# Two-block transformer kernel: the first input rows in two transfers, high parts of the split norms from PSUM, the first tile's statistics ahead of the context

## The diff under test

The first 256 rows come in two transfers, `x0` and `x0b`, of 128 KB each, one tile of 128 rows each, and the statistics of a tile wait for its own transfer. VectorE takes the statistics of the first tile ahead of those of the context. For the split norms, `lt` (out of PSUM into `full_t`) and `lh` (the cast) are replaced by `hi` and `whole`, which both read PSUM and apply gain and bias, one writing `hi_t` and the other `full_t`; for `b1` ScalarE does both halves of both, for `a3` and `b3` it does the first half and VectorE the second. `ll` waits for both and frees the banks. The lists of all engines are ordered anew; the diff shows parts of those of ScalarE and VectorE. The hunks left out feed the durations and dependences of the plan.

```diff
--- before.py
+++ after.py
@@ -105,7 +105,7 @@

 NP = 8

-FIRST = ("x0", "vec", "ctx", "q", "k0", "v0", "x1", "proj", "w1", "w2", "rows", "w1_0", "w1_1", "w1_3", "w1_2",
+FIRST = ("x0", "x0b", "vec", "ctx", "q", "k0", "v0", "x1", "proj", "w1", "w2", "rows", "w1_0", "w1_1", "w1_3", "w1_2",
          "w1_4", "w1_5", "w1_6")


@@ -113,7 +113,10 @@
 HOMES = [[("kv", 0), ("kv", 1), ("kv", 2), ("kv", 3), ("q", 0), ("q", 1), ("proj", 0), ("proj", 1)][n % REUSED]
          for n in range(len(ROUNDS))]

-BY_ACT = ["lt:b1", "out2:xa"]
+BY_ACT = ["out2:xa"]
+
+HIGH_BY = {"a3": (ACT_, DVE_), "b1": (ACT_, ACT_), "b3": (ACT_, DVE_)}
+WHOLE_BY = {"a3": (ACT_, DVE_), "b1": (ACT_, ACT_), "b3": (ACT_, DVE_)}

 LZ_BY_ACT = []

...
@@ -349,14 +352,18 @@
                 ([(DVE_, f"ll:{n}:{last_c}:0", b)] if split else []), behind=following(POOL_, f"lb:{n}:{{}}"))
             st = f"lt:{n}:{c}"
             add(PE, st, b, F * len(tiles) * TR, [zs[c]], claim=pair(st, b))
-            both = halves(st, b, act_us(w, 2), dve_us(w) + 0.12, [(PE, st, b), loaded["vec"]])
             if split:
-                if f"lt:{n}" in BY_ACT:
-                    add(ACT_, f"lh:{n}:{c}", b, act_us(2 * w) + 0.045, both, behind=following(ACT_, f"lh:{n}:{{}}"))
-                else:
-                    add(DVE_, f"lh:{n}:{c}", b, dve_us(w, True), both, behind=following(DVE_, f"lh:{n}:{{}}"))
-                    add(ACT_, f"lh:{n}:{c}", b, act_us(w) + 0.045, both, behind=following(ACT_, f"lh:{n}:{{}}"))
-                both = [add(DVE_, f"ll:{n}:{c}:{f}", b, dve_us(w), [(half_of(f"lt:{n}", f), f"lh:{n}:{c}", b)]) for f in (1, 0)]
+                us = {ACT_: act_us(w, 2), DVE_: dve_us(w) + 0.12}
+                both = []
+                for f in range(F):
+                    kinds = (("hi", HIGH_BY[n][f]), ("whole", WHOLE_BY[n][f]))
+                    parts_ = []
+                    for kind, e in kinds[::-1] if f else kinds:
+                        parts_.append(add(e, f"{kind}:{n}:{c}:{f}", b, us[e], [(PE, st, b), loaded["vec"]] +
+                                          (parts_ if e != kinds[kind == "hi"][1] else [])))
+                    both.append(add(DVE_, f"ll:{n}:{c}:{f}", b, dve_us(w), parts_, free=pair(st, b)))
+            else:
+                both = halves(st, b, act_us(w, 2), dve_us(w) + 0.12, [(PE, st, b), loaded["vec"]])
             low.append(both)
         return low

...
@@ -573,68 +580,69 @@
 SEQUENCE = {
 ...
     ACT_: """
-        exp:xa:0:1:0' exp:xa:1:0:0' out2:xa:0 exp:xa:1:1:0' val:xa:0:0' val:xa:1:0' out2:xa:0' lt:a3:0 lh:a3:0
-        table:gelu mlp0:0 mlp0:3 hhi:0 hhi:3 mlp0:1 hhi:1 mlp0:2 lt:a3:0' lh:a3:0' mlp0:4 mlp0:5 hhi:4 hhi:5 hhi:2
...
-        hhi:6' mlp0:7' mlp0:4' hhi:4' hhi:7' lt:b1:0 level:0 ctx:xb lh:b1:0 level:1 q:sa:0 k:sa:0 k:sa:1 stk:q:0
-        stk:k:0 stk:q:1 level:2 stk:k:1 q:sa:1 lt:b1:0' lh:b1:0' stk:q:2 stk:k:2 level:3 stk:q:3 k:sa:0' level:4
-        stk:k:3 level:5 stk:k:0' stk:k:1' level:6 k:sa:1' table:exp v:sa v:sa' stk:k:3' stk:k:2' level:7 exp:sa:0:0
...
-        level:19 table:tanh lt:b3:0 lt:b3:1 lh:b3:0 lh:b3:1 mlp1:0 mlp1:2 mlp1:3 hid:0 mlp1:1 hid:2 hid:3 mlp1:4 hid:1
+        exp:xa:0:1:0' exp:xa:1:1:0' out2:xa:0 whi:5 val:xa:1:0' val:xa:0:0' whi:0 out2:xa:0' hi:a3:0:0 whole:a3:0:0
+        table:gelu mlp0:1 hhi:1 mlp0:7 mlp0:2 mlp0:0 hhi:0 mlp0:6 hhi:7 hhi:2 mlp0:5 whole:a3:0:0' hi:a3:0:0' hhi:5
...
+        hhi:4' mlp0:7' mlp0:6' hhi:6' mlp0:5' hhi:7' hhi:5' level:0 whole:b1:0:0 hi:b1:0:1 hi:b1:0:0 whole:b1:0:1
+        level:1 level:2 q:sa:0 k:sa:0 k:sa:1 stk:q:0 stk:k:0 stk:k:1 stk:q:1 q:sa:1 hi:b1:0:1' hi:b1:0:0'
+        whole:b1:0:0' whole:b1:0:1' stk:q:2 stk:k:2 stk:q:3 level:3 level:4 stk:k:3 k:sa:0' table:exp stk:k:0'
+        stk:k:1' level:5 level:6 k:sa:1' v:sa' v:sa level:7 stk:k:3' stk:k:2' exp:sa:0:0 exp:sa:0:1 exp:sa:0:2
...
+        exp:xb:1:1 val:xb:0:1 val:xb:1:1 out2:xb:0 level:16 out2:xb:1 level:17 level:18 table:tanh level:19 hi:b3:0:0
+        hi:b3:1:0 whole:b3:0:0 whole:b3:1:0 mlp1:0 mlp1:3 hid:0 mlp1:1 hid:3 mlp1:5 mlp1:2 mlp1:4 hid:5 hid:1 hid:2
...
     DVE_: """
-        set:section set:sel ctxz ln:a1:0 ctxa ln:a1:1 lz:a1:0 set:mask lt:a1:0 ln:a1:0' ln:a1:1' ck:xa q:xa:0 lz:a1:0'
...
-        max:xa:0:1' max:xa:0:0' neg:xa:0' stats:0:0 nlow:xa:0' stats:1:0 out1:xa:1 out1:xa:0 stats:1:1 stats:3:1
-        stats:2:0 out3:xa:0 ln:a3:0 out3:xa:1 ln:a3:1 out1:xa:1' out1:xa:0' lz:a3:0 stats:3:0 lt:a3:0 lh:a3:0
-        ll:a3:0:1 ll:a3:0:0 out3:xa:0' out3:xa:1' ln:a3:0' ln:a3:1' stats:2:1 lz:a3:0' stats:8:1 lt:a3:0' lh:a3:0'
...
-        out2:xb:1 out3:xb:0 ln:b3:0 out3:xb:1 ln:b3:1 lz:b3:0 lz:b3:1 lt:b3:0 lt:b3:1 lh:b3:0 lh:b3:1 ll:b3:0:1
-        ll:b3:1:1 ll:b3:0:0 ll:b3:1:0 mlp1:0 mlp1:2 hid:0 mlp1:3 mlp1:1 hid:3 mlp1:4 hid:2 hid:1 hid:4 mlp1:5 mlp1:6
+        set:sel set:mask ln:a1:0 ctxz ln:a1:1 ctxa lz:a1:0 lt:a1:0 set:section ln:a1:0' ln:a1:1' ck:xa q:xa:0 lz:a1:0'
...
+        max:xa:0:1' max:xa:1:0' neg:xa:0' stats:0:0 nlow:xa:0' stats:1:1 out1:xa:1 out1:xa:0 stats:0:1 stats:3:0
+        stats:2:0 out3:xa:0 ln:a3:0 out3:xa:1 ln:a3:1 out1:xa:0' out1:xa:1' lz:a3:0 hi:a3:0:1 whole:a3:0:1 ll:a3:0:1
+        ll:a3:0:0 out3:xa:0' stats:2:1 out3:xa:1' ln:a3:0' ln:a3:1' stats:6:0 lz:a3:0' stats:4:1 hi:a3:0:1'
+        whole:a3:0:1' ll:a3:0:0' ll:a3:0:1' stats:3:1 stats:1:0 stats:7:1 ext:0 stats:6:1 scal:0:0 stats:8:0 stats:8:1
...
+        out1:xb:1 out2:xb:1 out3:xb:0 ln:b3:0 out3:xb:1 ln:b3:1 lz:b3:0 lz:b3:1 hi:b3:0:1 hi:b3:1:1 whole:b3:1:1
+        whole:b3:0:1 ll:b3:0:0 ll:b3:1:1 ll:b3:0:1 ll:b3:1:0 mlp1:0 mlp1:3 mlp1:1 hid:0 hid:3 mlp1:5 mlp1:2 mlp1:4
...
@@ -1034,7 +1042,11 @@
                     what = rest[0]
                     if what in BY_ACT_QUEUE:
                         continue
-                    if what in ("x0", "x1"):
+                    if what in ("x0", "x0b"):
+                        t = int(what == "x0b")
+                        sp.dma_start(xs[:, t, :], x[0:Q, :].rearrange("(p t) d -> p t d", t=T)[:, t, :]).then_inc(
+                            S(f"{what}_loaded"), 16)
+                    elif what == "x1":
                         g = int(what[1])
                         sp.dma_start(xs[:, T * g:T * g + T, :], x[g * Q:g * Q + Q, :].rearrange(
                             "(p t) d -> p t d", t=T)).then_inc(S(f"{what}_loaded"), 16)
@@ -1100,7 +1112,8 @@
                     pool.wait_ge(S("rows_loaded"), 16)
                     pool.wait_ge(S(f"rowz{b}"), T * k + T)
                     if rest[0] in ("a3", "b1", "b3"):
-                        pool.wait_ge(S(f"lo_t_{rest[0]}{b}"), F * len(sets(rest[0])))
+                        for c in range(len(sets(rest[0]))):
+                            drained(pool, (f"lt:{rest[0]}:{c}", b))
                     for t in sets(rest[0])[int(rest[1])]:
                         nc.gpsimd.tensor_tensor(xs[:, T * b + t, :], xs[:, T * b + t, :], rows[:, r, :], ALU.add).then_inc(
                             S(f"biased{b}"), 1)
@@ -1247,7 +1260,7 @@
                     if inst == "sa":

                         wn = f"{name}1"
-                        pe.wait_ge(S(f"lo_t_b1{b}"), F)
+                        drained(pe, ("lt:b1:0", b))
                         wait_weights(pe, wn)
                         pairs = []
                         for kt in range(F):
@@ -1469,7 +1482,7 @@

                     m = int(rest[0])
                     wait_split(pe, "w1")
-                    pe.wait_ge(S(f"lo_t_a3{b}"), F)
+                    drained(pe, ("lt:a3:0", b))
                     o = claim(pe, key)
                     pairs = []
                     for kt in range(F):
@@ -1495,11 +1508,13 @@
                     m = int(rest[0])
                     wait_weights(pe, "ff1")
                     if name == "mhi":
-                        for e in (ACT_, DVE_):
-                            pe.wait_ge(S(f"hi_b30_{e}"), len(sets("b3")))
+                        for f in range(F):
+                            for c in range(len(sets("b3"))):
+                                pe.wait_ge(S(f"hi_b30_{f}_{c}"), 1)
                         o, of = claim(pe, (f"mlp1:{m}", b)), hi_t["b3", 0]
                     else:
-                        pe.wait_ge(S("lo_t_b30"), F * len(sets("b3")))
+                        for c in range(len(sets("b3"))):
+                            drained(pe, (f"lt:b3:{c}", 0))
                         o, of = bank(key), lo_t["b3", 0]
                     for i, a in enumerate((HID, 0)):
                         for kt in range(F):
@@ -1575,16 +1590,20 @@
                     n = rest[0]
                     c_, w = columns(n, rest[1])
                     o = filled(act, key)
-                    for f in range(F if stage(st) in BY_ACT else 1):
+                    for f in range(1):
                         ins = nc.scalar.activation(full_t[n, b][:, f, c_], o[:, f, 0:w], ACT.Identity, bias=col(f"{n}_b", f),
```

(99 more changed lines are left out.)

34 lines of the change are left out of this document (7 added, 27 removed).

## The program it belongs to

```python
def reference(x, ctx_768, ...):
    def _L0_xattn_ref(x, y, ...):
        DIM1, DIM2, H = (256, 192, 16)
        HID = 4 * DIM1
        def layernorm(x, w, b):
            mu = jnp.mean(x, axis=-1, keepdims=True)
            var = jnp.mean((x - mu) ** 2, axis=-1, keepdims=True)
            return (x - mu) * jax.lax.rsqrt(var + EPS) * w + b
        B, N1, C1 = x.shape
        hd = C1 // H
        scale = hd ** (-0.5)
        xn = layernorm(x, ln1_w, ln1_b)
        yn = layernorm(y, ln2_w, ln2_b)
        q = (xn @ Wq).reshape(B, N1, H, hd).transpose(0, 2, 1, 3)
        kv = (yn @ Wkv).reshape(B, y.shape[1], 2, H, hd)
        k = kv[:, :, 0].transpose(0, 2, 1, 3)
        v = kv[:, :, 1].transpose(0, 2, 1, 3)
        attn = jax.nn.softmax(jnp.einsum('bhqd,bhkd->bhqk', q, k) * scale, axis=-1)
        o = jnp.einsum('bhqk,bhkd->bhqd', attn, v).transpose(0, 2, 1, 3).reshape(B, N1, C1)
        x = x + (o @ Wproj + bproj)
        h = jax.nn.gelu(layernorm(x, ln3_w, ln3_b) @ W1 + b1, approximate=False)
        x = x + (h @ W2 + b2)
        return x


    def _L1_xattn_ref(x, context, ...):
        B, N, D, H, M, CD = (2, 512, 256, 16, 77, 192)
        DH = D // H
        FF = 4 * D
        NBITS = 8
        EPS = 1e-05

        def fake_quant_w(w, n_bits=NBITS):
            """Per-tensor uniform affine INT8 fake-quant (UniformAffineQuantizerINT8) with STE."""
            levels = 2 ** n_bits - 1
            mn = jnp.min(w)
            mx = jnp.max(w)
            delta = (mx - mn) / levels
            zp = jnp.round(-mn / delta)
            wq = jnp.clip(jnp.round(w / delta) + zp, 0, levels)
            wdq = (wq - zp) * delta
            return w + jax.lax.stop_gradient(wdq - w)

        def layernorm(x, g, b):
            mu = jnp.mean(x, axis=-1, keepdims=True)
            var = jnp.mean((x - mu) ** 2, axis=-1, keepdims=True)
            return (x - mu) * jax.lax.rsqrt(var + EPS) * g + b

        def linear(x, w, b=None):
            y = x @ fake_quant_w(w).T
            return y if b is None else y + b

        def cross_attn(x, ctx, qw, kw, vw, ow, ob):
            Bq, Nq, _ = x.shape
            Nk = ctx.shape[1]
            q = linear(x, qw).reshape(Bq, Nq, H, DH)
            k = linear(ctx, kw).reshape(Bq, Nk, H, DH)
            v = linear(ctx, vw).reshape(Bq, Nk, H, DH)
            scale = DH ** (-0.5)
            sim = jnp.einsum('bihd,bjhd->bhij', q, k) * scale
            attn = jax.nn.softmax(sim, axis=-1)
            out = jnp.einsum('bhij,bjhd->bihd', attn, v).reshape(Bq, Nq, D)
            return linear(out, ow, ob)

        def geglu_ff(x, w1, b1, w2, b2):
            h = linear(x, w1, b1)
            hidden, gate = jnp.split(h, 2, axis=-1)
            return linear(hidden * jax.nn.gelu(gate), w2, b2)
        x = cross_attn(layernorm(x, ln1_g, ln1_b), layernorm(x, ln1_g, ln1_b), q1_w, k1_w, v1_w, o1_w, o1_b) + x
        x = cross_attn(layernorm(x, ln2_g, ln2_b), context, q2_w, k2_w, v2_w, o2_w, o2_b) + x
        x = geglu_ff(layernorm(x, ln3_g, ln3_b), ff1_w, ff1_b, ff2_w, ff2_b) + x
        return x
    x = _L0_xattn_ref(x, ctx_768, ...)
    x = _L1_xattn_ref(x, ctx_768, ...)
    return x
```

## Baseline

| | us |
|---|---|
| median of 3 runs | 143.59 (143.07 to 146.49) |
| profiled execution | 143.66 |
| its span, slowest core (core 1) | 141.9 |
| spans of the 8 cores | 140.6 to 141.9 |
| PE busy | 132.2 (93%) |
| DVE busy | 109.7 (77%) |
| ACT busy | 91.7 (65%) |
| POOL busy | 66.0 (47%) |

### Profiler output for the unedited kernel

The page is one execution under the profiler, slowest core; times in us unless marked ns, Lnnn a source line. Parts: engine busy times, 40 slices in busy tenths (PEclk is TensorE's granted clock), DMA queues, the critical chain, the costliest instruction groups (busy, mean ns, idle before and its releaser), DMA issues.

```text
span 141.9 us, 3422 instructions; the slowest of 8 cores (140.6 to 141.9 us)
## 1 busy us (share of the span) xinstructions
PE 132.2 (93%) x1220; PEld 109.2 (77%) x1220; DVE 109.7 (77%) x252; ACT 91.7 (65%) x175; POOL 66.0 (47%) x119
## 2 busy tenths in 40 slices
...
GB/s 109 168 310 314 254 256 348 326 333 256 23 0 2 5 0 0 5 0 0 0 5 0 0 2 5 0 0 0 5 0 0 7 0 5 0 0 5 0 2 74
DMA packets 2768, 9.99 MB, mean 70 GB/s; under 512 B 448, under 2 KB 768, under 8 KB 2112
## 3 DMA queue, kind: packets, MB, share of 16 engines
...
q10 hardware_dynamic: 80, 0.05, 0.1%
...
## 4 chain that ended last, share of the span: by engine, by line
PE 63%; DVE 13%; DMA 13%; SPq 4%; issue 3%; ACT 1%; POOL 0%; ACTq 0%; DVEq 0%
PE banks L1178 16%; DMA raw<-in_w_dram 13%; PE banks L1489 8%; PE banks L1192 7%; PE banks L1506 5%; PE banks L1409 5%; PE banks L1299 4%; PE banks L1518 3%; PE banks L1275 2%; PE banks L1241 2%; PE banks L1344 2%; SPq L1048 2%; DVE negmax_of L1852 2%; DVE ext L1992 2%; PE banks L1312 1%
## 5 line engine op out<-in xcount | busy, mean ns | idle before, releaser
L1192 PE MATMUL banks<-filler 128*128 128x128 f32 x122 | 20.5, 306 | 1.0 <-DVE filler L1707 1.0
L1852 DVE TENSOR_REDUCE negmax_of<-banks 128x4 f32<-128x1024 f32 x16 | 19.2, 1217 | 0.4
L1192 PEld LDWEIGHTS banks<-filler 128*128 128x128 f32 x122 | 17.3, 211 | 2.8 <-DVE filler L1707 1.0
L1105 POOL TENSOR_TENSOR xs<-xs,rows 128x256 f32<-128x256 f32 x16 | 11.4, 732 | 17.2 <-DVE lo_b L1814 8.5
L1076 POOL TENSOR_TENSOR rstd<-meanvar,half 128x2 f32<-128x2 f32 (+1 forms) x10 | 6.6, 656 | 22.7 <-DVE meanvar L1789 22.7
L1676 ACT ACTIVATE probs<-banks 128x1024 f32<-128x1024 f32 x16 | 15.2, 1031 | 1.4 <-PE banks L1344 1.4
L1990 DVE TENSOR_REDUCE ext<-raw 128x1 f32<-128x1024 f32 (+2 forms) x10 | 12.1, 1207 | 1.3 <-DMA raw<-in_w_dram 1.3
L1992 DVE TENSOR_REDUCE ext<-raw 128x1 f32<-128x1024 f32 (+2 forms) x10 | 11.9, 1204 | 0.0
L1119 POOL TENSOR_TENSOR hid_lo<-hid,hid_hi 128x256 fp32r<-128x256 f32 x16 | 11.4, 738 | 1.0 <-ACT hid_hi L1694 1.0
L1689 ACT ACTIVATE hid<-banks,vec 128x256 f32<-128x256 f32 x16 | 7.2, 472 | 6.9 <-PE banks L1178 6.9
L1113 POOL TENSOR_TENSOR w_lo<-w,w_hi 128x512 fp32r<-128x512 f32 x8 | 10.0, 1285 | 3.4 <-ACT w_hi L1543 3.4
...
## 6 DMA issues: line engine op xcount, KB each, us to landing
...
```

What stands on the lines that cost most here:

```text
L1105: nc.gpsimd.tensor_tensor(xs[:, T * b + t, :], xs[:, T * b + t, :], rows[:, r, :], ALU.add).then_inc(S(f"biased{b}"), 1)
L1192: nc.tensor.matmul(o[:, 0:WARM_N], filler[:], filler[:], start=True, stop=True)
L1852: nc.vector.tensor_reduce(negmax_of[:, g, t, 4 * qd:4 * qd + 4].rearrange("p (h par) -> p par h", par=2), o.rearrange("p par (h k) -> p pa ...
```

## Timing with the edit

New time over old: 0.988, so faster.

| | before | changed |
|---|---|---|
| median of the runs, us | 143.59 (143.07 to 146.49, 3 runs) | 141.77 (141.14 to 143.8, 4 runs) |
| median span of the 8 cores in the profiled execution, us | 141.3 | 139.2 |
| filler products | 122 | 122 |

The ratio of the changed kernel to the kernel before is 0.988, with a 95% interval of 0.9836 to 0.9924: 1.7 us less, and not by over 2%.

A forecast was written before the change was run, and what follows sets the result against it. TensorE, 93% busy, was taken to bound the middle, weight-row landing the start, and the last norm the end; +0.1 + 0.2 - 0.3 - 0.4 = -0.4 us turned 143.59 into 143.1 us, range 141.7 to 144.4 us.

The forecast's parts named there:

- the new order of all queues: Across all engines: the reordering of the queues was counted as noise, with no term of its own in the sum.
- The start: First rows and VectorE's statistics: first norm about 0.8 us earlier, gain ending at the 25.17 us weight-row wait, 0 at end.
- one more transfer ahead of the weights: Issuing queue at the start: another 0.4 us ahead of the weight rows, of which 0.1 us was counted.
- The norm ahead of the self-attention (`b1`): ScalarE in the middle: four passes cost +0.4 us per batch half, first hidden, second at 69.13 us counted +0.2 us.
- table load: ScalarE, 1.28 us at 78.96 us: moves before two stack copies, which may give back about 0.3 us.
- The last norm: End of the kernel: reading straight from PSUM drops the cast step before the first products, -0.4 us.

## Afterwards

### Why the kernel became faster, and where the prediction was wrong

The forecast was 143.1 us with a range of 141.7 to 144.4 us, and no change beyond 2%; measured were 141.77 us and a ratio of 0.988 (0.9836 to 0.9924). The range held by 0.07 us, and the direction held by luck. The parts that the forecast had priced gave next to nothing by themselves: a ratio of 1.0005 for the new start alone, and 143.51 us in one run, against 142.97 to 143.78 us before, for the direct high parts alone (high parts written straight from PSUM). The step that failed is the one that set the new order of all queues down as noise around a sum of -0.4 us: the order was most of the gain.

**The main cause: one order of products in the self-attention.** In the kernel before, TensorE's list put the four score products of the last head group ahead of the value products of the third. The last of the four needs a PSUM bank that VectorE frees only after it has read, scaled and transposed the second head group, and TensorE stood on it for 1.35 us, although value products behind it were ready. With the value products put ahead and nothing else changed, the way from the first exponential to the last value product fell from 17.89 to 16.68 us, the same as with the whole change (16.67 us). TensorE didn't pass the product that waited: the wait was gone when the list changed, with no other edit. The Trainium skill states the rule ("TensorE: Matmul & The Clock Gate", "Step-by-step: what each phase is for"): only weight loads are pulled ahead, products stay in program order. The trace agrees.

**0.5 us of that wait was made by GpSimd.** VectorE's multiply in that chain took 0.84 us where it takes 0.29 us alone, beside the second of two adds of GpSimd that ran until 97.69 us; it ended at 97.84 us. With only those adds moved to where GpSimd was idle, the stretch took 17.37 us, a ratio of 0.9954 (0.9926 to 0.9982). With the whole change but the old order of products it took 17.35 us, and the kernel's ratio was 0.992 (0.9893 to 0.9947). So the 1.2 us are 0.5 us of collision and 0.7 us of order; the new order alone is enough, as it hides both. The Trainium skill ("SBUF — State Buffer", "Who interferes with whom") states that a VectorE instruction with two SBUF inputs contends with a GpSimd instruction that reads SBUF, and that the order of issue decides which of the two waits. The traces agree both ways: the multiply waited for the add, and in the kernel with the adds moved a small GpSimd operation that started 0.03 us behind the multiply took 0.33 us instead of 0.19 us.

**The start: forecast right, and for the reason given.** I had said that the first norm comes 0.8 us earlier and that this ends in a wait for weight rows, at VectorE's second reduction of them. With the split transfer and the new place of the statistics alone, the first norm's transpose came 1.4 us earlier, VectorE's wait for the first weight rows, one reduction before the one I had named, grew from 0.32 to 1.71 us on the same core, and the ratio was 1.0005 (0.998 to 1.003). With these parts taken out of the changed kernel it kept its 0.989 (0.9856 to 0.9924). The 0.1 us that I charged for one more transfer ahead of the weights didn't show.

**The first cross-attention: not in the sum at all.** In the changed kernel the first MLP starts 0.73 us earlier than before, and it does so without the new start too (36.42 against 37.32 us). The lists of that stretch are new as well. But the landing of the weight rows is in that number: in kernels with the old lists of this stretch the MLP started anywhere from 36.73 to 37.32 us. Counted from VectorE's second reduction of weight rows, on the cores where it waited for their landing, the MLP comes after 12.42 to 12.44 us with the new lists and after 12.67 to 12.80 us with the old ones; on the cores that waited for no rows the difference is 0.3 us. So the lists give 0.25 to 0.3 us, which entry of them is not shown, and the rest of the 0.73 us came with an earlier landing.

**The norm ahead of the self-attention (`b1`): mis-sized.** I had +0.2 us for ScalarE's four passes in place of two and a cast. Alone, the direct high parts cost 0.59 us between the end of the first MLP and the first exponential. In the changed kernel this stretch loses only 0.27 us. Its table load stands 4 us earlier, where I had counted 0.3 us back; that size fits the difference of 0.32 us, but no run moved the table load by itself, and other entries of these lists moved with it: why the loss is smaller there stays open.

**The last norm: right.** I had -0.4 us. With the direct high parts alone the way from the first transpose of that norm to the first product fell from 2.30 to 1.99 us. In the changed kernel it fell to 1.66 us, while the way to that transpose grew by 0.22 us, where the trace shows GpSimd rounding weights for 1.50 us just when the first tile's inverse deviation is due (no run moved that task alone); together -0.42 us. By themselves the direct high parts are no gain: the last norm gave 0.31 us, `b1` took 0.59 us, and the norm ahead of the first MLP another 0.20 us.

So the new sum reads: -1.2 us (order of products and collision), -0.25 to -0.3 us (lists of the first attention), +0.3 us (`b1` in the new lists), -0.4 us (last norm), 0 (start): about -1.6 us. The runs show -1.7 us. The two traces differ by 2.2 us, of which 0.4 to 0.5 us is the earlier landing of the weight rows in that execution.
